# Two of the 17 pairs of a step get the lower part of their product from an accumulating DMA

**Profile.** The page is one execution under the profiler, slowest core; times in us unless marked ns, Lnnn a source line. Parts: engine busy times, 40 slices in busy tenths (PEclk is TensorE's granted clock), DMA queues, the critical chain, the costliest instruction groups (busy, mean ns, idle before and its releaser), DMA issues.

```text
span 1036.3 us, 9650 instructions
## 1 busy us (share of the span) xinstructions
PE 947.2 (91%) x3196; PEld 595.4 (57%) x3196; DVE 749.5 (72%) x752; ACT 413.4 (40%) x530; POOL 854.2 (82%) x480
## 2 busy tenths in 40 slices
PE   0016999999999999999999999999999999999989
PEld 0003666666666666666666666666666666666655
DVE  2205887777788887777788877777787888787760
ACT  0402444433443444443343444343345455555432
POOL 6745998888679888888678988888679999999971
PEclk9999999999999999999999999999999999999999
DMA  6223222232122232222112322222112222222000
GB/s 149 43 60 82 70 69 69 70 70 48 39 53 66 69 70 69 70 69 55 41 45 66 70 69 68 70 69 66 35 38 61 65 65 65 65 65 65 1 1 0
DMA packets 44727, 61.62 MB, mean 59 GB/s; under 512 B 9414, under 2 KB 18102, under 8 KB 44679
## 3 DMA queue, kind: packets, MB, share of 16 engines
q1 hardware_dynamic: 34754, 56.16, 21.3%
q0 software_dynamic: 6144, 3.16, 2.3%
q10 hardware_dynamic: 3780, 1.70, 0.7%
HBM read 57.83 MB, written 3.15 MB: 59 GB/s over the span
## 4 chain that ended last, share of the span: by engine, by line
PE 90%; POOL 5%; DMA 2%; issue 2%; SPq 1%; DVE 0%; ACT 0%; DVEq 0%; POOLq 0%; ACTq 0%
PE acc L353 22%; PE acc L354 21%; PE acc L360 13%; PE acc L362 13%; PE acc L370 6%; PE acc L369 6%; PE right L336 6%; POOL rows L262 4%; PE x_bank L315 1%; DMA left<-x_dram 1%; PE mix_bank L322 1%; PE right L410 1%; SPq L252 1%; DMA x_dram<-x_full 0%; DVE prod L493 0%
## 5 line engine op out<-in xcount | busy, mean ns | idle before, releaser
L269 POOL TENSOR_TENSOR prod_lo<-prod,prod_hi 128x1024 fp32r<-128x1024 f32 x282 | 668.4, 2385 | 120.0 <-ACT prod_hi L606 118.2
L493 DVE TENSOR_TENSOR prod<-right,left 128x1024 f32<-128x1024 f32 x512 | 606.7, 1220 | 190.5 <-PE acc L354 135.0
L606 ACT CAST prod_hi<-prod 128x1024 fp32r<-128x1024 f32 x282 | 296.2, 1050 | 533.8 <-DVE prod L493 518.6
L360 PE MATMUL acc<-prod_hi,w_hi 128*128 128x512 f32 x564 | 264.3, 469 | 13.6 <-ACT prod_hi L606 9.7
L353 PE MATMUL acc<-prod,w_full 128*128 128x512 f32 x524 | 270.0, 597 | 0.0
L354 PE MATMUL acc<-prod,w_full 128*128 128x512 f32 x524 | 268.2, 593 | 0.0
L362 PE MATMUL acc<-prod_hi,w_lo 128*128 128x512 f32 x564 | 223.1, 396 | 0.0
L262 POOL DMA_INDIRECT rows<-in_tbl,idx x192 | 185.1, 964 | 37.6 <-issue 28.6
L354 PEld LDWEIGHTS acc<-prod,w_full 128*128 128x128 f32 x524 | 99.7, 190 | 127.5 <-issue 127.5
L360 PEld LDWEIGHTS acc<-prod_hi,w_hi 128*128 128x128 f32 x564 | 107.0, 190 | 68.3 <-issue 35.2
L369 PE MATMUL acc<-prod_lo,w_hi 128*128 128x512 f32 x282 | 137.6, 488 | 0.0
(11 more groups left out here) (55 smaller groups left out, 332.8 us busy)
## 6 DMA issues: line engine op xcount, KB each, us to landing
left<-x_dram SPq DMA_DIRECT2D x192, 256.0 KB
rows<-in_tbl,idx POOLq DMA_INDIRECT x192, 2.4
x_dram<-x_full SPq DMA_DIRECT2D x32, 96.0 KB, 1.9
left<-in_L_rec_W ACTq DMA_DIRECT2D x24, 64.0 KB
prod<-in_L_rec_W SPq DMA_DIRECT2D x18, 64.0 KB
top<-in_W_top SPq DMA_DIRECT2D x1, 512.0 KB, 4.6
left<-in_picks SPq DMA_DIRECT2D x1, 384.0 KB, 3.5
top<-in_W_top SPq DMA_DIRECT2D x1, 256.0 KB, 5.2
```

The lines of the kernel that those rows point to most:

```text
L269: nc.gpsimd.tensor_tensor(prod_lo[:, n % PARTS], prod[:, AT[s, j] % RING], prod_hi[:, n % PARTS].bitcast(F32), ALU.subtract).then_inc(lo_r ...
L360: nc.tensor.matmul(acc, w_hi[:, n, e, :], prod_hi[:, part % PARTS, e, :], start=(first and e == 0), stop=False)
L493: nc.vector.tensor_tensor(prod[:, slot], r, two, ALU.mult).then_inc(multiplied, 1)
L606: nc.scalar.copy(prod_hi[:, n % PARTS], prod[:, AT[s, j] % RING]).then_inc(hi_ready, 1)
```

**Starting point.**

| | before |
|---|---|
| median of three | 1036.47 us |
| the profiled execution, its time | 1038.11 us |
| its span | 1036.3 us |
| PE busy | 947.2 us, 91% |
| POOL busy | 854.2 us, 82% |
| DVE busy | 749.5 us, 72% |
| ACT busy | 413.4 us, 40% |
| the chain that ended last | PE 90%, POOL 5%, DMA 2% |
| DMA moved | 61.62 MB, mean 59 GB/s |

**Computes.**

```python
e = stack([tbl_f[ids[:, f]] for f in range(48)], axis=1)          # (512, 48, 32)
x0 = transpose(e, (0, 2, 1)); xk = x0
for i, (W, b) in enumerate(((W0, b0), (W1, b1))):                 # C = 128
    cross = einsum('bkf,bkg->bkfg', x0, xk).reshape(B, 32, 48 * xk.shape[2])
    z = relu(einsum('bkc,cd->bkd', cross, W) + b)
    if i != 1: xk, direct = split(z, 2, axis=2)
    else: direct = z
    results.append(direct)
h = concatenate([concatenate(results, axis=2).sum(axis=1), dense_ctx], axis=1)
y = relu(relu(h @ W_top1 + b_top1) @ W_top2 + b_top2) @ W_top3
```

**Patch.** A third kind of pair, A, stands at pairs 5 and 9 of every step. VectorE writes its product to a ring of its own (`prod_a`, three deep). ScalarE writes the negated rounded product to `prod_n`, and TensorE multiplies it by negated weights. When TensorE is done with it, GpSimd issues a DMA that adds the product onto `prod_n`, which leaves product minus rounded product in it. Nine positions after the pair, TensorE multiplies that by the high weights. A step has 7 P, 8 N and 2 A in the first 24 steps, and 10 P, 5 N and 2 A after them. `prod_hi` and `prod_lo` have four slots instead of five. The weights of the A pairs are also written negated, once, before the steps.

```diff
-KIND_GATHER = "PNPNN" "PNPNPNPNPNPN"
-KIND_AFTER = "PNPPN" "PPNPPNPPNPPN"
+KIND_GATHER = "PNPNN" "APNPANPNPNPN"
+KIND_AFTER = "PNPPN" "APPNAPPNPPPN"
...
 RING = 6
-PARTS = 5
-LO_LAG = 2
+PARTS = 4
+LO_LAG = {"P": 2, "A": 9}
+ADD_AFTER = 2
+ARING = 3
...
+        prod_a = sb("prod_a", [P, ARING, 2, COLS], F32)
+        prod_n = sb("prod_n", [P, ARING, 2, COLS], F32R)
+        wn_hi = sb("wn_hi", [P, len(ADDED), 2, C], F32R)
+        wn_lo = sb("wn_lo", [P, len(ADDED), 2, C], F32R)
...
# GpSimd
+            def add(s, j):
+                n = ADD_AT[s, j]
+                pool.wait_ge(neg_used, n + 1)
+                nc.gpsimd.dma_start(prod_n[:, n % ARING], prod_a[:, n % ARING], accum_op=ALU.add) \
+                    .then_inc(added[n % ARING], 16)
...
                         low(s, j)
+                    before = (s, j - ADD_AFTER) if j >= ADD_AFTER else (s - 1, j + NP - ADD_AFTER)
+                    if before in ADD_AT:
+                        add(*before)
...
# TensorE, main(s, j, ...)
+                elif KINDS[s][j] == "A":
+                    n, k = ADDED.index(j), ADD_AT[s, j]
+                    pe.wait_ge(neg_ready, k + 1)
+                    for e in range(2):
+                        nc.tensor.matmul(acc, wn_hi[:, n, e, :], prod_n[:, k % ARING, e, :],
+                                         start=(first and e == 0), stop=False)
+                        last = nc.tensor.matmul(acc, wn_lo[:, n, e, :], prod_n[:, k % ARING, e, :],
+                                                start=False, stop=False)
+                    last.then_inc(neg_used, 1)
...
# TensorE, low(s, j, closes)
+                if KINDS[s][j] == "A":
+                    k = ADD_AT[s, j]
+                    pe.wait_ge(added[k % ARING], 16 * (k // ARING + 1))
+                    nc.tensor.matmul(acc, w_hi[:, n, 0, :], prod_n[:, k % ARING, 0, :], start=False, stop=False)
+                    nc.tensor.matmul(acc, w_hi[:, n, 1, :], prod_n[:, k % ARING, 1, :], start=False, stop=closes) \
+                        .then_inc(adds_done, 1)
+                    return
...
# TensorE, order of the late lower parts
-                    while late and (late[0][0] < s and late[0][1] - NP <= j - LO_LAG or
-                                    late[0][0] == s and late[0][1] <= j - LO_LAG):
-                        ls, lj = late.pop(0)
+                    for ls, lj in list(late):
+                        if lj - NP * (s - ls) > j - LO_LAG[KINDS[ls][lj]]:
+                            continue
+                        late.remove((ls, lj))
...
# VectorE, multiply(s, j)
+                if KINDS[s][j] == "A":
+                    n = ADD_AT[s, j]
+                    to = prod_a[:, n % ARING]
+                    if n >= ARING:
+                        dve.wait_ge(added[n % ARING], 16 * (n // ARING))
...
# ScalarE
+            def negate(s, j):
+                n = ADD_AT[s, j]
+                act.wait_ge(multiplied, AT[s, j] + 1)
+                if n >= ARING:
+                    act.wait_ge(adds_done, n - ARING + 1)
+                nc.scalar.mul(prod_n[:, n % ARING], prod_a[:, n % ARING], -1.0).then_inc(neg_ready, 1)
```

More of the change, by code:

```diff
@@ L47 @@
 GATHER_STEPS = (NBLK - 1) * TPB
-KIND_GATHER = "PNPNN" "PNPNPNPNPNPN"
-KIND_AFTER = "PNPPN" "PPNPPNPPNPPN"
+KIND_GATHER = "PNPNN" "APNPANPNPNPN"
+KIND_AFTER = "PNPPN" "APPNAPPNPPPN"
 KINDS = [KIND_GATHER if s < GATHER_STEPS else KIND_AFTER for s in range(TILES + 1)]
-SPLIT = [j for j in range(NP) if "P" in (KIND_GATHER[j], KIND_AFTER[j])]
+SPLIT = [j for j in range(NP) if {"P", "A"} & {KIND_GATHER[j], KIND_AFTER[j]}]
+ADDED = [j for j in range(NP) if "A" in (KIND_GATHER[j], KIND_AFTER[j])]
 NATIVE = [j for j in range(NP) if "N" in (KIND_GATHER[j], KIND_AFTER[j])]
 RING = 6
-PARTS = 5
-LO_LAG = 2
+PARTS = 4
+LO_LAG = {"P": 2, "A": 9}
+ADD_AFTER = 2
+ARING = 3
 GATHERS_PER_STEP = 7
@@ L81 @@
 PART_AT = {sj: n for n, sj in enumerate(PARTED)}
+ADDS = [sj for sj in ALL if KINDS[sj[0]][sj[1]] == "A"]
+ADD_AT = {sj: n for n, sj in enumerate(ADDS)}
+RINGED = [sj for sj in ALL if sj not in ADD_AT]
+RING_AT = {sj: n for n, sj in enumerate(RINGED)}
 WHOLE = [sj for sj in ALL if KINDS[sj[0]][sj[1]] == "N"]
@@ L192, in build @@
         lo_ready = sem("lo_ready")
+        neg_ready = sem("neg_ready")
+        neg_used = sem("neg_used")
+        added = [sem(f"added{n}") for n in range(ARING)]
+        adds_done = sem("adds_done")
         whole_done = sem("whole_done")
@@ L215, in layer_closed @@
             whole = [j for j in js if KINDS[s][j] == "N"]
+            adds = [j for j in js if KINDS[s][j] == "A"]
+            if adds:
+                engine.wait_ge(adds_done, ADD_AT[s, adds[-1]] + 1)
             engine.wait_ge(parts_done, PART_AT[s, parted[-1]] + 1)
@@ L268, in low @@
                 pool.wait_ge(hi_ready, n + 1)
-                nc.gpsimd.tensor_tensor(prod_lo[:, n % PARTS], prod[:, AT[s, j] % RING],
+                nc.gpsimd.tensor_tensor(prod_lo[:, n % PARTS], prod[:, RING_AT[s, j] % RING],
                                         prod_hi[:, n % PARTS].bitcast(F32), ALU.subtract).then_inc(lo_ready, 1)
+            def add(s, j):
[3 more added lines that the diff above has]
+                    .then_inc(added[n % ARING], 16)
             pool.wait_ge(ids_in, 16)
@@ L289, in _ @@
                         low(s, j)
+                    before = (s, j - ADD_AFTER) if j >= ADD_AFTER else (s - 1, j + NP - ADD_AFTER)
+                    if before in ADD_AT:
+                        add(*before)
                 for f in fetch:
                     gather(m, f)
+            for j in range(NP - ADD_AFTER, NP):
+                if (TILES, j) in ADD_AT:
+                    add(TILES, j)
         @block.tensor
@@ L347, in main @@
                     pe.wait_ge(z_summed, s - 1)
-                slot = AT[s, j] % RING
                 if KINDS[s][j] == "N":
                     pe.wait_ge(multiplied, AT[s, j] + 1)
-                    n = NATIVE.index(j)
+                    n, slot = NATIVE.index(j), RING_AT[s, j] % RING
                     final = j == (NP0 - 1, NP - 1)[layer] and not open_parts
@@ L366, in low @@
                 acc = (acc0 if j < NP0 else acc1)[:]
-                n, part = SPLIT.index(j), PART_AT[s, j]
+                n = SPLIT.index(j)
+                if KINDS[s][j] == "A":
[5 more added lines that the diff above has]
+                    return
+                part = PART_AT[s, j]
                 pe.wait_ge(lo_ready, part + 1)
@@ L393, in _ @@
                         main(s, j, [q for q in late if q[0] == s and (q[1] >= NP0) == layer])
-                        if KINDS[s][j] == "P":
+                        if KINDS[s][j] != "N":
                             late.append((s, j))
-                    while late and (late[0][0] < s and late[0][1] - NP <= j - LO_LAG or
-                                    late[0][0] == s and late[0][1] <= j - LO_LAG):
-                        ls, lj = late.pop(0)
+                    for ls, lj in list(late):
+                        if lj - NP * (s - ls) > j - LO_LAG[KINDS[ls][lj]]:
+                            continue
+                        late.remove((ls, lj))
                         end = NP0 - 1 if lj < NP0 else NP - 1
-                        more = [x for x in range(lj + 1, end + 1) if KINDS[ls][x] == "P"]
+                        more = [q for q in late if q[0] == ls and (q[1] < NP0) == (lj < NP0)]
                         low(ls, lj, not more and (s > ls or j >= end))
@@ L459, in _ @@
                                                    ALU.subtract)
+                    if j in ADDED:
+                        last = nc.vector.tensor_tensor(wn_lo[:, ADDED.index(j), e, :],
+                                                       w_hi[:, n, e, :].bitcast(F32), w, ALU.subtract)
             last.then_inc(w_los, 1)
@@ L467, in multiply @@
                 t = s if j < NP0 else s - 1
-                n = AT[s, j]
-                slot = n % RING
                 if j in FIRST:
@@ L473, in multiply @@
                     dve.wait_ge(left_in, 16 * NA * (s + 1))
[L474 to L479, removed]
+                if KINDS[s][j] == "A":
[3 more added lines that the diff above has]
+                        dve.wait_ge(added[n % ARING], 16 * (n // ARING))
+                else:
+                    n = RING_AT[s, j]
+                    to = prod[:, n % RING]
+                    if n >= RING:
+                        ps, pj = RINGED[n - RING]
+                        if KINDS[ps][pj] == "N":
+                            dve.wait_ge(whole_done, WHOLE_AT[ps, pj] + 1)
+                        else:
+                            dve.wait_ge(lo_ready, PART_AT[ps, pj] + 1)
                 at = t % LEFTS * NA
@@ L482, in multiply @@
                     dve.wait_ge(mix_ready, t + 1)
-                    nc.vector.tensor_tensor(prod[:, slot, 0, :], right[:, g[0] % BANKS, :], one(at + a[0]), ALU.mult)
```

(16 more changed lines are left out.)

**Forecast.** The prediction took TensorE to bound the kernel in the steps: 0.34 us less in each of 32 steps, about 11 us, with 1 us taken back, 1036.5 - 11 + 1 = 1026.5 us, range 1023 to 1039 us.

**Outcome.** Faster: a run takes 0.98% less time than it did.

The changed kernel took 1026.09 us (median of four, 1024.80 to 1027.13) against 1036.12 us for the kernel before (median of four): a ratio of 0.9902, with a 95% interval of 0.9885 to 0.9919. That is 10.0 us less. The profiled execution took 1025.62 us, its span 1023.8 us.

The account below looks back on a forecast made before the run.

Parts of the forecast that it names:

- 0.34 us a step: On TensorE in 32 steps of layer 1: 1.72 us becomes 1.38 us, a gain of about 11 us in all.
- GpSimd keeps up: On GpSimd in each step: one subtraction of 2.38 us less, two DMA issues of 0.96 us more, load down 0.5 us.
- ScalarE does the same work: On ScalarE: its work was claimed not to change, with no cost counted.
- The landing: Between the DMA's issue and TensorE's use: 512 KB added in SBUF within six positions, some 10 us.
- a slower outcome: GpSimd held by issues or sums landing late: 32 steps each 1 us longer, near 1068 us; chance of slower 0.18.
- The term that was mis-sized: 1 us taken back from the gain for the last A pair and the shorter ring of parts.
- The extra weights: Before the steps: claimed to be made while the first gathers run, with no cost counted.

**Why the prediction was right.**

The change replaced one full-width pair (N) and one split pair (P) of every step by two pairs (A) that get their lower part from an accumulating DMA. The prediction said 1026.5 us, faster by 10; the kernel took 1026.09 us against 1036.12.

**The main cause, shown.** TensorE is the bound, with no gap from the fourth transposes on until the start of the last step, where it waited 3.42 us for a sum of VectorE (3.9 us in the kernel before). One N of four long records, 1.72 us, became six float32r matmuls of 0.23 us, 1.38 us together. The prediction took 0.34 us a step from this. The steps fell from 29.05 to 28.70 us while gathers ran and from 28.04 to 27.63 us afterwards, 0.35 and 0.41 us. From the fourth transposes to the last, 28 steps, the profiled executions took 807.51 us before and 797.22 us after, so 10.3 of the gain lies in the steps themselves. Two runs separate the parts. With the accumulating DMAs kept and one P turned back into N, the kernel took 1036.39 us, the old time (ratio 0.9998, 0.9984 to 1.0012). With the exchange kept and no accumulating DMA, most steps were again 28.70 us and the late ones 27.63. The Trainium skill, "FP8 and Floating Point Precision", section "TensorE Precision Notes", says that true float32 takes four passes through the array. This case comes near it: 0.86 us against 0.23 for one in float32r, a factor of 3.7, so six float32r matmuls beat two of float32.

**What the DMA is for.** The prediction said that GpSimd keeps up because one subtraction of 2.38 us gives way to two issues of 0.96 us. The issues took 0.98 us while gathers ran, and in the late steps GpSimd was busy 92.00 us in 100, against 91.73 before. The same exchange with every lower part left to GpSimd took 1029.37 us (ratio 0.9937, 0.9918 to 0.9957): GpSimd was busy 100.00 us in 100 of the late steps, four gather steps came out longer by 1.6 us together, and TensorE waited 0.59 and 1.36 us for it near the end. A part of these two waits came back, as TensorE's next wait, for a sum of VectorE, was shorter (2.26 us against 3.42). So of the 10.0 us, some 6.7 come from the exchange alone by the medians, and about 3 more are kept because the DMA takes work off GpSimd. That difference is small, but all four runs without the DMA lie above all four with it (1028.50 us at the least against 1027.13 at the most), and the waits in the trace say where it comes from. The Trainium skill, "DMA: Bandwidth & Descriptors", section "SWDGE vs HWDGE vs iDMA", says that an accumulate during a DMA has to be issued from GpSimd. The trace has all 64 on GpSimd's queue, so the relief is one subtraction less two issues, never the whole subtraction.

The prediction also said that ScalarE does the same work. It does not: it rounds one product more in each step of layer 1, and its busy time rose from 413.4 to 450.3 us. That cost nothing here, as ScalarE was busy 57.18 us in 100 in the late steps.

**The landing.** The prediction estimated that 512 KB would be added within the 10 us between issue and use. The DMA landed in 5.7 us by the median, 4.5 at least and 8.6 at most, and TensorE never waited for it. The time between issue and use was longer than the 10 us of the prediction: GpSimd issued one add at 428.94 us and TensorE used the sum at 442.87, which leaves 13.93 - 5.7 = 8.2 us to spare. GpSimd's issue in order of time, and the two matmuls that use the sum, from the chain of the changed kernel:

```profile
428.94 0.97 POOL L294 DMA_DIRECT2D prod_n<-prod_a  x1 [1.46 <-PE acc L392]
...
442.87 0.23 PE acc L410
443.10 0.24 PE acc L411
```

With the use moved from nine positions to four, the kernel took 1094.75 us. The prediction named a slower outcome in which the sum lands after its turn. That mechanism is real, and the nine positions keep it away. The Trainium skill, "DMA: Bandwidth & Descriptors", section "Anatomy of one DMA — SWDGE (gpsimd) path", fits a DMA as 2.0 us plus its bytes over 436e3 a microsecond. That would be about 3.2 us for 512 KB, an estimate from the page; the measurement decides, and it says 5.7 for an accumulating DMA inside SBUF.

**The term that was mis-sized.** The prediction took back 1 us for the last A pair and for the ring of four parts (the slots of `prod_hi` and `prod_lo`) instead of five. The ring's cost does not show, and the last A pair was not measured by itself. ScalarE did wait longer for a free part (62.3 us in total against 13.2), but with five parts the wait was 18.4 us and the steps 28.69 and 27.63 us, unchanged. That kernel took 1023.13 us, 3 us less; between its profiled execution and that of the changed kernel, the 797.22 us from the fourth transposes to the last are the same, and the difference lies ahead of and behind them. By the steps alone the gain is 24 x 0.35 + 8 x 0.41 = 11.7 us. The profiled spans differ by 12.5 us, the medians by 10.0, so the agreement with 1026.5 to within half a microsecond is partly luck. The extra weights, made while the first gathers run, cost nothing that shows: with them the first transposes started between 66.3 and 68.9 us, without them at 67.5. Executions of one kernel differ by 2 to 6 us here, and part of it lies before the steps begin.

**What to carry to other kernels.**

When one engine has no gap, price the change on that engine alone, instruction by instruction from the chain of waits, and treat every other engine as a condition: does it still finish within the step that gets shorter? A helper engine at 92% was pushed to 100% here and the steps kept their length until its lead was used up, so look at the last steps and not only at the middle. An accumulating DMA is a fair way to take a subtraction from GpSimd if the use stands further behind the issue than the landing takes, which was up to 8.6 us here; 12 to 15 us between issue and use, in all but the last two steps, hid it. With the use four positions behind the pair most uses stood 5 to 9 us behind the issue, waits included, and the kernel was 69 us slower.

**What the runs showed of the hardware.**

- An accumulating DMA of 512 KB within SBUF held GpSimd for 0.98 us while gathers ran and for 0.85 to 0.88 us in late steps, and landed in 4.5 to 8.6 us (9.3 in the kernel with the short lag). Twice in a step of 28 us it raised the DMA engines' share from 0.27 to 0.46 in the stretch from 800 to 900 us, and a step on TensorE was not lengthened by it (29.04 against 29.05 us).
- GpSimd's subtraction took 197.2 / 83 = 2.38 us before and 176.9 / 73 = 2.42 us beside the accumulating DMAs. What slows it was not tried.
- Three rows of the chain of the changed kernel at its start:

```profile
84.05 0.43 PE acc L401
84.48 0.43 PE acc L399
...
103.51 0.43 PE right L367
```

  TensorE's granted clock was 0.97 in the stretch from 100 to 200 us in the kernel before and in the changed one, and 1.00 in the profiled run with five parts. In the first steps, after TensorE had sat idle for the rows, a float32r matmul took 0.43 us, and later 0.23. Around the end of its wait of 3.42 us, at 986.66 us, the clock was 0.66 from 985 to 990 us, and such a matmul took 0.43 us again; with five parts it was 1.00 from 982 to 988, behind the same wait. The Trainium skill, "TensorE: Matmul & The Clock Gate", section "What's actually happening", knows two levels, 1.2 and 2.4 GHz, and the two durations agree with them. The interval from the third transposes to the fourth was 29.72 us in the changed kernel and 28.54 with five parts, with the steps behind them the same, so the clock at the start was worth about 1 us between these two executions, by this estimate.
